# Matmuls of ones placed in TensorE's waits at three places of a four-layer transformer kernel

## The edit

`stay_busy(n, to)` issues n matmuls of a 128x128 tile of ones against itself, read four times over (512 columns, fp32r), into a PSUM bank that nothing reads before it is written again. Nothing waits for them, and they wait for nothing of their own; they stand in TensorE's fixed order. They are put in at: a1, slots -2 and -1 (5 + 8 in slot -2, 5 in slot -1, bank 0); a3, before and after the first scores (12 and 12, bank 7); f3, before `turn_x(s, 1)` and after `logits3(1)` (20 and 18, bank 0).

```diff
+        def stay_busy(n, to):
+
+            for _ in range(n):
+                pe.matmul(bank[to].rearrange("p (a c) -> p a c", a=4), ones_r[:, :],
+                          ones_r[:, :].rearrange("p (a c) -> p a c", a=1).broadcast_to([P, 4, P]), start=True, stop=True)
...
             def slot(m):
                 lead, score, new = 0 <= m + 2 < NG, 0 <= m < NG, 0 <= m + 4 < NG
+                if n and m in (-2, -1):
+                    stay_busy(5, 0)
                 if lead:
                     scores(m + 2, 0)
...
                 if new:
                     project_qk(m + 4, 0)
+                if n and m == -2:
+                    stay_busy(8, 0)
                 if lead:
                     scores(m + 2, 1)
...
             project_qk(0, range(TAIL3, PROJ3))
             project_v(0)
+            stay_busy(12, 7)
             scores(0, 0)
+            stay_busy(12, 7)
             for i in range(STEPS):
...
             pe.wait_ge(*of("index", 1))
+            stay_busy(20, 0)
             turn_x(s, 1)
             logits3(1)
+            stay_busy(18, 0)
             choose(0)
             for n in range(2):
                 turn_slot(n)
```

## The program it belongs to

```python
x = L0_attn_x                                   # 32 x 256 x 128
x = _layernorm(x + _L0_attn_ref(x, ...)); x = _layernorm(x + _L0_ffn_ref(x, ...))
x = _layernorm(x + _L1_attn_ref(x, ...)); x = _layernorm(x + _L1_ffn_ref(x, ...))
x = _layernorm(x + _L2_attn_ref(x, ...)); x = _layernorm(x + _L2_ffn_ref(x, ...))
x = _layernorm(x + _L3_attn_ref(x, ...)); x = _layernorm(x + _L3_ffn_ref(x, ...))

# L1_attn: 16 heads of 8
attn = softmax(einsum('bhnd,bhmd->bhnm', q, k) / scale)
out = einsum('bhnm,bhmd->bhnd', attn, v)        # then @ w_out
# L3_attn: 8 heads of 16, q, k, v with bias
scores = einsum('bngh,bmgh->bnmg', q, k) / scale
probs = softmax(scores, axis=-1)                # axis -1: over the heads
ctx = einsum('bnmg,bmgh->bngh', probs, v)
# L3_ffn: 8 experts, the two best of each token
topv, topi = top_k(x @ Wgate + bgate, 2); topw = softmax(topv)
z = (x @ W1 + b1) * (x @ W2 + b2)               # of each expert
g = z @ Wg + bg
o = g * sigmoid(g) * (z @ Wl + bl)
y = o @ W3 + b3                                 # summed with topw
```

## The kernel as it stood

| | |
|---|---|
| time, median of 3 runs | 744.98 us (744.6 to 746.35) |
| the profiled execution, span of the slowest core | 741.5 us |
| spans of the 8 cores in it | 730.9 to 741.5 us |
| PE busy | 611.5 us (82%), 3718 matmuls |
| DVE busy | 433.9 us (59%) |
| ACT busy | 379.0 us (51%) |
| POOL busy | 284.0 us (38%) |
| chain that ended last | PE 61%, DVE 14%, POOL 8%, issue 6%, ACT 6% |

### Profiler output for the unedited kernel

How to read it: one execution, slowest core, us unless ns; L and a number is a source line. 1 busy time by engine, 2 the same in 40 slices (tenths; PEclk the granted TensorE clock), 3 DMA queues, 4 the chain that set the end, 5 groups by cost and what they waited for, 6 DMA issues and landing times.

```text
span 741.5 us, 11215 instructions; the slowest of 8 cores (730.9 to 741.5 us)
## 1 busy us (share of the span) xinstructions
PE 611.5 (82%) x3718; PEld 441.8 (60%) x3718; DVE 433.9 (59%) x903; ACT 379.0 (51%) x704; POOL 284.0 (38%) x255
## 2 busy tenths in 40 slices
PE   5799979999799986767999999777767298998970
PEld 3566537878466543354676667455444287897860
DVE  5877745251578832266757475889899434333432
ACT  4587776452477753554555455658333033443430
POOL 4155741100100003436764566226886705225014
PEclk9999999999589979999999899979896589999995
DMA  2221400000000008000000000390000201111001
GB/s 66 72 78 30 126 17 2 0 1 1 1 2 3 2 13 238 0 1 1 0 1 0 1 0 1 113 284 11 1 5 4 79 8 40 58 41 40 16 28 51
DMA packets 36664, 26.60 MB, mean 36 GB/s; under 512 B 4801, under 2 KB 34802, under 8 KB 36610
## 3 DMA queue, kind: packets, MB, share of 16 engines
q1 hardware_dynamic: 35586, 23.79, 11.3%
q0 software_dynamic: 1024, 2.10, 0.9%
HBM read 20.25 MB, written 5.51 MB: 35 GB/s over the span
## 4 chain that ended last, share of the span: by engine, by line
PE 61%; DVE 14%; POOL 8%; issue 6%; ACT 6%; DMA 2%; another core or an unknown queue 1%; SPq 1%; POOLq 0%; DVEq 0%; ACTq 0%
PE banks L1505 10%; PE banks L1538 6%; PE banks L1993 5%; PE banks L1785 5%; PE banks L1362 5%; PE banks L1415 4%; PE banks L1374 3%; PE banks L1398 3%; PE banks L1969 2%; DVE neg_max L2152 2%; POOL early_r L707 2%; PE banks L2015 2%; POOL mid L835 2%; DVE max L2553 2%; POOL sorted L716 1%
## 5 line engine op out<-in xcount | busy, mean ns | idle before, releaser
L2152 DVE TENSOR_REDUCE neg_max<-banks 128x4 f32<-128x1024 f32 x64 | 78.3, 1224 | 30.5 <-PE banks L1374 21.2
L821 POOL TENSOR_TENSOR early<-early 128x512 f32<-128x512 f32 (+1 forms) x48 | 70.9, 1501 | 45.3 <-DVE early L2409 32.7
L1505 PE MATMUL banks<-xTr,early_r 128*128 128x512 f32 (+1 forms) x304 | 81.7, 413 | 3.7 <-ACT early L1146 2.2
L1505 PEld LDWEIGHTS banks<-xTr,early_r 128*128 128x128 f32 (+1 forms) x304 | 55.0, 186 | 24.0 <-issue 4.7
L919 ACT ACTIVATE early<-banks 128x1024 f32<-128x1024 f32 x64 | 64.9, 1014 | 6.6 <-PE banks L1398 6.1
L2416 DVE TENSOR_TENSOR early_r<-early,wg_upper 128x512 fp32r<-128x512 f32 (+2 forms) x52 | 45.3, 876 | 38.0 <-ACT wg_upper L1155 37.9
L1362 PE MATMUL banks<-xT,aug 128*128 128x256 f32 x192 | 56.0, 421 | 2.2 <-ACT xT L883 1.3
L1374 PE MATMUL banks<-k_p,q_p 64*128 64x256 f32 (+1 forms) x256 | 35.1, 354 | 14.1 <-DVE neg_max L2152 10.5
L688 POOL TENSOR_TENSOR rstd<-mv,epsc 128x2 f32<-128x2 f32 x8 | 1.7, 214 | 115.0 <-DVE mv L2181 115.0
L1374 PEld LDWEIGHTS banks<-k_p,q_p 64*128 64x128 f32 (+1 forms) x256 | 21.3, 203 | 35.8 <-issue 17.4
L2635 DVE TENSOR_TENSOR mid<-banks,mid 128x256 f32<-128x256 f32 x30 | 12.7, 425 | 50.1 <-ACT mid L1276 44.0
(11 more groups left out here) (302 smaller groups left out, 1598.9 us busy)
## 6 DMA issues: line engine op xcount, KB each, us to landing
early<-in_L_ffn_h_wT SPq DMA_DIRECT2D x8, 256.0 KB, 2.9
early<-in_L_ffn_W SPq DMA_DIRECT2D x2, 1024.0 KB, 7.3
early<-in_L_ffn_Wg SPq DMA_DIRECT2D x2, 1024.0 KB, 12.5
early<-in_L_ffn_Wl SPq DMA_DIRECT2D x2, 1024.0 KB, 13.6
sorted<-max SPq DMA_DIRECT2D x2, 960.0 KB, 8.0
aug<-sorted SPq DMA_DIRECT2D x6, 320.0 KB, 3.5
result<-mid SPq DMA_DIRECT2D x30, 64.0 KB, 1.5
mid<-in_L_ffn_Wg SPq DMA_DIRECT2D x1, 1408.0 KB, 7.1
```

Of the source, the lines that this page charges most:

```text
L821: pool.tensor_tensor(h, h, share2[0:n, j % 2, :], op=ALU.mult).then_inc(s["scaled"], 1)
L1505: ins = pe.matmul(to, w[a], x[:, b, :], start=(k == 0), stop=(k == 2))
L2152: dve.tensor_reduce(neg_max[:, g % 2, :, 2 * pair:2 * pair + 2].rearrange("p q b -> p b q"), banks[:, 2:4, :].rearrange("p b (q n) -> p b ...
```

## On the chip

Faster: a run takes 1.1% less time than it did.

The changed kernel took 738.66 us (median of 13 runs) against 748.56 us (13 runs of the kernel before beside it). The ratio is 0.989, with a 95% interval of 0.9862 to 0.9918; on the 744.98 us of the first measurement that is 736.8 us.

A forecast was written before the change was run, and what follows sets the result against it. TensorE, 82% busy, was taken to set the pace at the three places only because its clock was 0.50 there. Gains of 5.5 + 1 + 3.3 = 9.8 us, less 1.5 us, gave 736.7 us, range 731 to 742.

The forecast's parts named there:

- second attention, forecast 5.5: Second attention: slots 0 and 1 each 1.9 us shorter and the two before them together 1.7 us, counted as 5.5 us.
- last attention, forecast 1: Last attention: the second twelve ones fill a 3.82 us wait; VectorE stays the limit behind it, so 1 us is counted.
- last FFN, forecast 3.3: Last FFN, 591 to 600 us: the chain's matmuls at half clock halve, a gain of 3.3 us.
- the terms said 9.8: Sum of the gains at the three places: 5.5 + 1 + 3.3 = 9.8 us.
- The 1.5 us taken off: Whole kernel: 1.5 us off the gain for unfilled waits of 2 to 3 us, in which the clock may fall again.
- The cost of one filler: All three places: one 512-column matmul of ones costs 0.43 us at half clock and 0.23 us at full.
- slots 0 and 1: Second attention: each 1.9 us shorter, as about 40 matmuls take 4.1 us at full clock instead of 6.0.
- 6.7 us of matmuls at half clock: Last FFN, 591 to 600 us: about 6.7 us of the chain is matmuls at half clock, which halve: 3.3 us.
- the twenty fillers: Last FFN: twenty ones from 575.1 us at clock 1.0 end at 579.7, before the normalized rows at 581.6.
- The way to slower: All three places: clock falls anyway, ones outlast waits by about 1.8, 1.4 and 4.1 us, giving 752 us; slower chance 0.05.

## Review

### Why the prediction was right, and where its terms were off

**The main cause.** The prediction said that the fillers (the matmuls of ones) would give the work behind them the full clock, and nothing else. That held. The kernel got faster by 1.1% (ratio 0.989, 0.9862 to 0.9918) because the 512-column matmuls of ones kept TensorE's granted clock at 1.0 (2.4 GHz), or brought it back, in three stretches where it had been 0.5 (1.2 GHz). With the same numbers of matmuls at the same places but 16 columns each, the clock fell to 0.50 at all three as before, and the kernel took 0.9994 (0.996 to 1.0028) of the time of before; ahead of the slots of the last FFN the eighteen short ones even held TensorE about as long (3.99 us, against 4.37 us with 512 columns). With the ones at one place alone, that place's stage moved: the second attention 91.1 to 86.7 us, the last attention 114.4 to 112.5 us, the slots of the last FFN 119.5 to 117.4 us (on cores 4 to 7, which show no long stall there). These single gains, 4.4 + 1.9 + 2.1 = 8.4 us, are near 1.1% of 745 us, 8.2 us. The nearness is no proof to a tenth: each is read from one execution, the untouched stages differ by up to 3.4 us between executions, and the interval of the ratio reaches from 6.1 to 10.3 us.

**The total.** The forecast was 736.7 us against 744.98, a gain of 8.3 us; 0.989 of 744.98 is 736.8 us. That it came so near is in part luck. By stage the gains were 3.9 us (second attention, forecast 5.5), 1.7 us (last attention, forecast 1) and 2.1 us (last FFN, forecast 3.3): 7.7 us where the terms said 9.8. The 1.5 us taken off covered most of the difference, and errors of both signs stand inside the terms.

**The cost of one filler, 0.23 us at full and 0.43 us at half clock, was right.** Twelve took 2.99 us and eighteen 4.37 us at full clock, the tail of the last included; three matmuls of 512 columns take 0.70 us at full clock and 1.29 us at half. The Trainium skill, on the page "TensorE: Matmul & The Clock Gate", section "Wait — 56ns, not 53.3ns?", has 215.7 ns warm and 426.7 ns cold from start to start at 512 columns. The trace agrees with the cold figure (0.43 us each) and shows a little more than the warm one (0.23 us each).

**The second attention was forecast at 5.5 us, all at its beginning, and gave 3.9 us (4.4 with the ones there alone).** The step that failed is that slots 0 and 1, the first two full steps of its pipeline over groups of heads, would run at once at the 4.1 us of the steady state. The fillers fitted as forecast (the wait of 2.36 us became 0.48), and the first values (the first group's matmuls with the attention weights) came 25.0 us after the stage's first projection before and 22.1 us after: 2.9 us. But with TensorE fast, ScalarE held slot 0: its table load of 1.28 us stood right before the first exponential, TensorE waited 1.45 and 1.02 us for the exponentials, and behind these waits the clock fell once more on every core (0.83 from 200 to 210 us on core 1). The gap to the second values was 5.1 us instead of 4.3: it was 6.2 to 6.4 us on the three cores where the clock stayed low for 10 us, and 4.0 to 4.6 us on the five where it did for 3.4 us. So of the 5.5 us forecast at the beginning 2.1 came. With the table taken ahead, in ScalarE's idle time, the first values came at 20.1 us, the clock stayed at 1.00 in that stretch on six of eight cores and the whole attention took 84.0 us instead of 87.2 (one execution). The other 1.8 us of this stage's gain were not forecast at all, which is luck for its term: its last five gaps between the values of one group and the next sum to 21.5 us instead of 23.3, because a later low stretch of the clock, around slots 12 and 13, is missing on more cores. It was missing on 10 of 16 cores in the two kernels with the ones here and a late table, on 7 of 8 with the ones and the table early, and on 10 of 40 in the five profiles that had none of 512 columns there. Why a filled beginning makes that later fall rarer stays open; with so few executions, part of the 1.8 us can be chance.

The Trainium skill, on the page "ScalarE: Activation LUTs", section "What ACT_TABLE_LOAD costs", gives about 1283 ns for the load and 1380 ns for a drain with it. The trace agrees with the first (1.28 us); of a drain it shows nothing here, as the load starts 0.02 us after the copy before it ends and the exponential 0.02 us after the load.

**The last attention was forecast at 1 us and gave 1.7 to 1.9.** That VectorE limits it is right (its wait of 3.82 us became 1.50 us, not nothing), but the matmuls right behind that wait, 1.23 and 3.57 us at half clock, took 0.74 and 1.98 us, 2.1 us less, and nearly all of that reached the end of the stage, more than assumed. The two larger ones, in the kernel before and after, core 1:

```profile
489.60 3.57 PE L1725 MATMUL banks<-xT,aug 128*128 128x512 f32 x4
```

```profile
484.57 1.98 PE L1735 MATMUL banks<-xT,aug 128*128 128x512 f32 x4
```

**The last FFN was forecast at 3.3 us and gave 2.1.** The step that failed is that 6.7 us of matmuls at half clock would halve on the chain. The 6.7 us were too many to begin with: in the nine microseconds read for it TensorE was busy for 7.52 us at a mean clock of 0.58, and the last 1.4 of them were busy at full clock, which leaves 6.1 us at half and 3.1 us to gain. And not all of that reached the end: the first two gaps between slots fell from 3.3 us and 4.0 to 5.3 us to 2.3 and 3.2 us, and the third stayed at 4.2. Between the matmuls stand two waits, each for an operation of ScalarE and then one of VectorE, that the clock does not shorten (0.77 and 0.71 us before). Core 1, kernel after:

```profile
585.82 0.30 PE L1968 MATMUL banks<-ident,aug 128*128 128x128 f32 x1 [0.77 <-DVE mid_r L2631]
...
588.14 0.44 PE L1990 MATMUL banks<-ident,mid 128*128 128x128 f32 x2 [0.81 <-DVE mid L2638]
```

On two of the eight cores, one of them among cores 4 to 7, the clock also fell again in the first slots, and the second gap was 4.3 us. A second step failed at no cost: the twenty fillers were to start right behind the last transposes at full clock and to be done 2 us before the rows they stand ahead of. They started 1.46 us behind the last transposes, ran mostly at half clock, took 7.38 us, and the normalized rows were turned 8.7 us behind those transposes, where it had been 6.5 us. The wait of 5.58 us for the slots' DMA absorbed that. With these twenty left out, and the eighteen behind them kept, the slots still took 116.9 us and the first gaps 2.3 and 3.1 us: the eighteen alone brought the clock back in time.

**The 1.5 us taken off for waits left unfilled** stood for a real thing, the fall at 201 to 206 us, but named neither the place nor ScalarE. **The way to slower**, a clock that falls all the same and fillers at half clock that outlast their waits, did not happen: only the twenty of the last FFN outlasted theirs, and they had slack behind them.

### What to carry to other kernels

Look for stretches where the granted clock is at half while TensorE is busy for most of the time (8.16 of 10 us here), and for the wait ahead of each: matmuls that nothing waits for, as long as that wait at the clock they will really get, buy the full clock for the work behind it. Price only the work that TensorE itself holds, and look next for the engine that takes over (here ScalarE's table load and its 1.28 us), because its waits can bring the clock down again. Verify by stage on all cores rather than by the total: each place was worth 0.3 to 0.6%, which the ratios of the single places (intervals of about 0.8%) could not show, while the stretch of the last attention, for one, came out at 114.0 to 114.4 us in all five kernels that left it as it was.

### What the runs showed of the hardware that was not expected

- A matmul of 16 columns with its own weights held TensorE about 0.22 us at the granted clock 0.50 (eighteen in 3.99 us), as long as one of 512 columns at clock 1.0 (0.23 us); at clock 1.0 it held it about 0.12 us (twelve in 1.48 us). With TensorE recorded busy for 4.38 of 4.50 us by those of 16 columns the clock still did not rise.
- In the kernel before, the clock stayed at 0.50 from 190 to 200 us with TensorE 8.16 of 10 us busy, and at 0.52 in the next ten microseconds with 8.95 busy; eighteen matmuls of ones alone, 5.70 us long, brought it back in the last FFN.
- What sets the slowest core is in part something else. On cores 0 to 3, and on 1 and 3 most of all, several engines stall together around slots 8 and 9 and again around slots 19 to 21 of the last FFN, in every kernel here, with and without ones. Chain of the kernel before, core 1:

```profile
621.41 3.08 another core or an unknown queue
...
627.70 3.07 another core or an unknown queue
```

  On core 3 of the kernel after two such gaps between slots were 9.2 and 5.2 us instead of 3.7. What stalls them stays open.
